# A transformer block on one core: the moving operand of the q, k and up products comes from a copy in which each chunk is one row

### What is the reference?

```python
def reference(x, ...):
    x = x + _layernorm(_attn(_layernorm(x), w_q, w_k, w_v, w_o, gate, memory, memory_norm))
    x = x + _layernorm(_ffn(_layernorm(x), W_up, W_down, W_q, keys, down_embed, up_embed))
    return x
# in _attn:  q = h @ w_q.T;  k = h @ w_k.T;  v = h @ w_v.T; then chunks of 128 tokens with a running state
# in _ffn:   dense = silu(h @ W_up.T) @ W_down.T, with W_up 1024 x 256
#            sim = product keys of h @ W_q.T;  h @ down_embed.T weighs the chosen of 1024 experts
```

### What was edited?

Two new buffers hold each tile's two chunks as contiguous rows, [128, 2, 2, 128]. ACT fills them by one copy a tile and layer norm, from the third tile on: the `xn2` copy ahead of the eviction of the memory product, the `xn1` copy ahead of that of y. The q, k and up products of those tiles read the copy; their stationary sides are as before. v, route and down go on reading `xn1T` and `xn2T`.

```diff
+        xn1_even, xn2_even = (sb(n, [P, 2, DC, P]) for n in ("xn1_even", "xn2_even"))
...
+        def xn1_moving(t, c):
+            return xn1T[:, t % 2, :, c] if t < EARLY else xn1_even[:, t % 2, c, :]
+
+        def xn2_moving(t, c):
+            return xn2T[:, t % 2, :, c] if t < EARLY else xn2_even[:, t % 2, c, :]
...
+                    wait(pe, s_xn2_even, t[10] + 1 - EARLY)
                     wait(pe, s_state_ready, t[10] + 2, KEPT)
...
                         last = product(u_ps[1][:, k * P:(k + 1) * P], DC, lambda c: wupT[:, c, ic * P:(ic + 1) * P],
-                                       lambda c: xn2T[:, t[10] % 2, :, c])
+                                       lambda c: xn2_moving(t[10], c))
...
                         last = product(u_ps[0][:, k * P:(k + 1) * P], DC, lambda c: wupT[:, c, ic * P:(ic + 1) * P],
-                                       lambda c: xn2T[:, t[10] % 2, :, c])
+                                       lambda c: xn2_moving(t[10], c))
...
                     moved(pe, s_xn1_blocks_in, t[7], BLOCKS, TILES, EARLY)
+                    wait(pe, s_xn1_even, t[7] + 1 - EARLY)
...
-                            last = product(qk_ps[:, col:col + P], DC, lambda c: w[:, c, ec * P:(ec + 1) * P], lambda c: xn1T[:, t[7] % 2, :, c])
+                            last = product(qk_ps[:, col:col + P], DC, lambda c: w[:, c, ec * P:(ec + 1) * P], lambda c: xn1_moving(t[7], c))
...
# ACT
+                if t[9] is not None and t[9] >= EARLY:
+                    act.wait_ge(s_route_scores_in_psum, t[9] + 1)
+                    wait(act, s_up_0_in_psum, t[9] - 1)
+                    nc.scalar.copy(xn2_even[:, t[9] % 2, :, :], xn2T[:, t[9] % 2, :, :].rearrange("p n c -> p c n")).then_inc(s_xn2_even, 1)
                 if t[7] is not None:
...
+                if t[5] is not None and t[5] >= EARLY:
+                    moved(act, s_xn1_blocks_in, t[5], BLOCKS, TILES, EARLY)
+                    wait(act, s_qk_in_psum, t[5] - 1)
+                    nc.scalar.copy(xn1_even[:, t[5] % 2, :, :], xn1T[:, t[5] % 2, :, :].rearrange("p n c -> p c n")).then_inc(s_xn1_even, 1)
                 if t[12] is not None:
                     act.wait_ge(s_y_in_psum, t[12] + 1)
```

More of the change, by code:

```diff
@@ L186, in sandwich_kernel @@
         s_ue_cent = sem("up_embed_centred")
+        s_xn1_even = sem("xn1_chunks_ready")
+        s_xn2_even = sem("xn2_chunks_ready")
         s_last_ps = sem("last_weights_turned")
```

### Where does the old version spend its time?

The page is one execution under the profiler, slowest core; times in us unless marked ns, Lnnn a source line. Parts: engine busy times, 40 slices in busy tenths (PEclk is TensorE's granted clock), DMA queues, the critical chain, the costliest instruction groups (busy, mean ns, idle before and its releaser), DMA issues.

```text
span 2858.4 us, 48065 instructions
## 1 busy us (share of the span) xinstructions
PE 2829.4 (99%) x14724; PEld 2294.9 (80%) x14724; DVE 2424.2 (85%) x6125; ACT 2525.0 (88%) x3618; POOL 2055.1 (72%) x2460
## 2 busy tenths in 40 slices
PE   8899999999999999999999999999999999999999
PEld 6688788878888888888788878888888788788877
DVE  5888888888888888888888888888888888888886
ACT  5888998899888989888998898888989888998997
POOL 3677777777777777777777777777777777777674
PEclk9999999999999999999999999999999999999999
DMA  4576667766766766676667766666767676667664
GB/s 120 140 174 166 166 172 172 167 169 169 170 165 170 171 168 167 169 173 167 165 172 173 167 168 170 168 166 170 171 168 167 169 173 166 167 171 171 151 152 120
DMA packets 450053, 471.58 MB, mean 165 GB/s; under 512 B 234883, under 2 KB 384516, under 8 KB 449796
## 3 DMA queue, kind: packets, MB, share of 16 engines
q0 software_dynamic: 52832, 199.77, 36.1%
q1 hardware_dynamic: 396964, 268.74, 31.1%
HBM read 137.37 MB, written 131.20 MB: 94 GB/s over the span
## 4 chain that ended last, share of the span: by engine, by line
PE 95%; ACT 1%; DVE 1%; issue 1%; POOL 1%; DMA 1%; SPq 0%; POOLq 0%; DVEq 0%; ACTq 0%
PE banks L684 89%; PE banks L828 4%; PE banks L810 2%; POOL sums L532 0%; DMA g_parts<-w_way 0%; DVE w_blocks L1117 0%; DVE prob L1109 0%; DMA wexp<-wexp 0%; ACT prob L979 0%; PE banks L619 0%; PE banks L627 0%; PE banks L641 0%; DMA w_way<-w_blocks 0%; PE banks L661 0%; PE banks L698 0%
## 5 line engine op out<-in xcount | busy, mean ns | idle before, releaser
L532 POOL TENSOR_TENSOR sums<-scores 128x1024 f32<-128x1024 f32 x512 | 1002.3, 2037 | 76.0 <-ACT scores L1018 76.0
L518 POOL TENSOR_TENSOR rstd<-var_eps,minus_half 128x1 f32<-128x1 f32 x512 | 501.9, 980 | 43.0 <-ACT y_sq L928 15.3
L684 PEld LDWEIGHTS banks<-xn2T,wupT 128*128 128x128 f32 x4096 | 484.0, 188 | 9.4 <-DVE state L1171 3.0
L684 PE MATMUL banks<-xn2T,wupT 128*128 128x128 f32 x4096 | 486.2, 274 | 2.1 <-DVE state L1171 2.1
L684 PE MATMUL banks<-deT,xn2T 128*128 128x512 f32 x1024 | 484.4, 596 | 2.4 <-DVE picked L1064 2.0
L684 PE MATMUL banks<-ue,gT 128*128 128x256 f32 x2048 | 462.8, 379 | 0.3 <-ACT gT L957 0.3
L684 PE MATMUL banks<-wdownT,hT 128*128 128x256 f32 x2048 | 462.8, 379 | 0.2 <-ACT y_sb L1014 0.2
L684 PEld LDWEIGHTS banks<-wdownT,hT 128*128 128x128 f32 x2048 | 389.0, 190 | 56.8 <-issue 3.0
L684 PEld LDWEIGHTS banks<-ue,gT 128*128 128x128 f32 x2048 | 388.7, 190 | 52.7 <-ACT gT L957 0.7
L570 POOL TENSOR_TENSOR wexp<-wexp,w_last 128x1 f32<-128x1 f32 x127 | 131.6, 1036 | 385.1 <-ACT z_last L1007 385.1
L684 PEld LDWEIGHTS banks<-deT,xn2T 128*128 128x128 f32 x1024 | 191.9, 197 | 130.9 <-issue 121.2
(11 more groups left out here) (162 smaller groups left out, 6661.2 us busy)
## 6 DMA issues: line engine op xcount, KB each, us to landing
wexp<-wexp POOLq DMA_DIRECT2D x127, 1024.0 KB, 9.1
wexp<-wexp POOLq DMA_DIRECT2D x127, 512.0 KB, 4.7
w_way<-w_blocks SPq DMA_DIRECT2D x127, 512.0 KB, 2.6
g_parts<-w_way SPq DMA_DIRECT2D x508, 128.0 KB, 4.9
xn_way<-xn_blocks SPq DMA_DIRECT2D x248, 128.0 KB, 1.8
x_in<-_attn_hidden_states_dram SPq DMA_DIRECT2D x128, 128.0 KB, 2.2
out_dram<-x_out SPq DMA_DIRECT2D x128, 128.0 KB, 1.8
xn1T<-xn_way SPq DMA_DIRECT2D x500, 32.0 KB, 2.2
```

What stands on the lines that cost most here:

```text
L518: return nc.gpsimd.tensor_tensor(rstd[:, n, m:m + 1], var_eps[:, n, m:m + 1], minus_half[:, :], ALU.pow)
L532: return nc.gpsimd.tensor_tensor(sums[:, k, :, :], scores[:, k, 0:XIN].unsqueeze(2).broadcast_to([P, XIN, NKEYS]), scores[:, HEADS + k, :] ...
L684: last = nc.tensor.matmul(out, lhs(c), rhs(c), start=(start and c == 0), stop=(stop and c == chunks - 1))
```

### How fast was the old version?

| what | value |
|---|---|
| median of three runs | 2863.18 us |
| the profiled execution: time, span | 2860.13 us, 2858.4 us |
| PE busy | 2829.4 us (99%), 14724 instructions |
| PE weight loads busy | 2294.9 us (80%) |
| ACT busy | 2525.0 us (88%), 3618 instructions |
| DVE busy | 2424.2 us (85%) |
| GpSimd (POOL) busy | 2055.1 us (72%) |
| granted TensorE clock | 0.998 of full |
| DMA | mean 165 GB/s |

### Faster or slower?

About level: a run takes 0.43% less time than it did.

The changed kernel takes 2849.69 us (median of five runs, 2846.88 to 2852.36), against 2862.65 us for the kernel before in the same comparison (2858.59 to 2863.46). The ratio is 0.9957, 95% interval 0.9944 to 0.9971: 8 to 16 us less.

A forecast was written before the change was run, and what follows sets the result against it. The prediction took PE to bound the kernel: 2863 us before, less 17 for closer q, k and up records, plus 3 for doubt, with the copies absorbed, gives 2849 us, between 2838 and 2867.

The forecast's parts named there:

- PE is the bound, and only denser records pay: PE's groups follow without idle time; the change pays only if a tile's 48 q, k and up records run closer together.
- The distance between starts, not the length of a record, shows the cost: Matmul records on PE last 274 ns with either layout; their starts lie 113.7 ns apart strided in up, 110.8 contiguous in sig.
- The size of that term: Layout gain in q, k and up: 48 x 2.8 ns = 0.13 us a tile, 17 us over 125 tiles.
- the baseline of 110.8 ns: Contiguous distance between record starts, taken from three distances of the sig group (0.607 us), uncertain by some 0.4 ns.
- The doubt that the prediction named: The 2.8 ns might come from up writing eight output ranges where sig writes one, instead of from the layout.
- The discount of 3 us for doubt: 3 us added back to the forecast time in case the 2.8 ns is not due to the layout.
- The copies are absorbed: Two added ACT copies, 0.73 us a tile, fit in ACT's 1.08 us a tile of waiting for the up products.
- The slack of the mix eviction: On ACT, the mix eviction starts some 0.25 us later; 0.3 us remain before PE's state products, so no new PE wait.
- The strongest way to slower: Delayed mix and y evictions make PE wait 0.1 us in each of 128 steps, without layout gain: 2876 us.

### Why was the prediction right, and which term was mis-sized?

**The main cause.** The moving operand of the q, k and up products was read at 8 bytes between elements and is now read from contiguous rows. That shortens the distance between the starts of matmul records: up from 3.64 to 3.57 us a tile, q and k from 1.81 to 1.79, 92 ns over 48 records, 1.9 ns each. Groups that do not read the copy grew by 8 ns, so a step is 85 ns shorter, and over 125 tiles that is 11 us, of a measured 13 us (2862.65 to 2849.69, interval 8 to 16; the profiled spans differ by 10.4). With the same copies, waits and buffers but the old layout in the copy, the kernel took 2860.96 us, as before (ratio 1.0003, 0.9994 to 1.0012).

**PE is the bound, and only denser records pay: right.** The prediction read from the waits of 0.0 us ahead of PE's groups that nothing but PE's own pace counts. After the change PE is idle for 0.12 us of the 1000 between 1000 and 2000 us, and a step is shorter by what the q, k and up groups save (92 ns) less what the v and memory groups grew (8 ns). That growth comes with the layout: v took 865 ns again with the old layout in the copy, and 871 with contiguous rows and no copies.

**The distance between starts, not the length of a record, shows the cost: right for 8 bytes.** Records of 128 columns were 274 ns with either layout, and are 275 after. The prediction took 113.7 ns between starts in the strided up group against 110.8 in the contiguous product of sig with itself (a group of four records), and gave the 2.8 ns to the layout.

**The size of that term: too large.** The step that missed is the baseline of 110.8 ns. By the starts of single records, window 1000 to 2000 us, the sig group has 109.2 ns behind its first record and 111.7 behind the other three; the contiguous up group of the changed kernel has the same, 109.2 once and then 111.7. So a mean over three distances, one of them the short first one, was too low to stand for groups of 32 and 8. The strided q and k groups ran at 113.3 ns, as did most of the strided up group (its first three distances were 116.6, 114.9 and 115.0, the one to q 115.8). That makes 1.9 ns a record in the mean and not 2.8, and 12 us over 48 x 125 records where the prediction had 17; some 1 us of it is lost in the groups that grew. The doubt that the prediction named, that sig writes one output range and up eight, is settled by the same figures: contiguous, both run at 111.7 ns.

**The discount of 3 us for doubt** had no mechanism behind it. It offset about half of what the layout's term had too much and brought the sum to 2849, so that the close hit on 2849.69 is partly luck.

**The copies are absorbed: right in the outcome, wrong in the wait that does it.** They last 0.42 us each instead of the 0.36 of the nearest copy. With the copies and PE's waits for them in place but unread, the kernel took 2860.91 us (ratio to before 1.0002); with the contiguous rows read and not refreshed, so with no copies, 2850.12 us, no less than with them. The prediction had ACT's wait for the up products, 49.8 us over 46 tiles, absorb them; with the copies alone that wait only went to 48.4. ACT had also been waiting for DVE in two places, for the transpose of the weights and for `rden` (13.2 and 8.7 us over the same tiles); with the copies alone 0.3 and 0.2 us are left there. The slack of the mix eviction, which PE needs ahead of the state products, was not used up either: the prediction had it start 0.25 us later with 0.3 us left, and in the step read it moved by 0.04 us, with 0.54 left of 0.58.

**The strongest way to slower** that the prediction named was 0.1 us of PE waiting in each step, from used-up slack, with no gain from the layout. Neither half came: PE was idle for 0.12 us in 46 steps, and the layout did bring its part.

**8 bytes against 16.** The two steps cost very different amounts. Against contiguous rows, 8 bytes cost 1.9 ns in a record of 128 columns, and 23 ns in one of 512 whose stationary side lay at 8 bytes too. With 16 bytes between tokens the q, k and up records followed each other in 228 to 230 ns instead of 113 to 114, and the kernel took 3549.18 us. Only steps of 4, 8 and 16 bytes ran, so the runs show neither where between 8 and 16 bytes the cost jumps nor what makes it.

### What carries over to other kernels?

Where TensorE is busy from end to end, look at the distance between the starts of its records for each layout of the moving operand; here neither the length of a 128-column record (274 ns at 8 bytes, 275 contiguous) nor PE's idle time (0.04 and 0.12 us in 1000) showed what the read at 8 bytes cost, and the distances did (113.3 and 111.7 ns). Take the distance from groups of like length: four records were too few, as the first distance of the contiguous sig and up groups was 2.5 ns shorter than the rest (109.2 against 111.7). The copies that make the moving operand contiguous cost nothing here (ratio 1.0002 with the copies alone), as ACT had waits of 13.2 and 8.7 us in those 1000 that took them up; look for such waits before adding a copy. Even so 8 bytes against 4 was worth only 0.4%, while 16 bytes cost 24%. A constant operand can be laid out contiguous once, at setup: with down_embed at 8 bytes, on records whose stationary side lay at 8 bytes too, this kernel took 0.8% longer.

### What did the runs show of the hardware?

- With the float32 moving operand of the up products at 16 bytes between elements, PE ran at half the pace: 7.31 us for 32 records of 128 columns against 3.64 at 8 bytes and 3.57 contiguous, at a granted clock of 0.998 to 0.999 of full in all three. PE counts as busy for 99% of the span even so (3517.4 of 3541.5 us).
- Contiguous records of 128 columns start 111.7 ns apart, and 109.2 behind the first of the sig group and of the up group; at 8 bytes q and k records start 113.3 ns apart (window 1000 to 2000 us).
- At 8 bytes the cost was small: 1.9 ns in a record of 128 columns, 23 ns in one of 512 (record length 593 to 614 ns there, in the window 1000 to 2000 us). The stationary side of the 512-column records is itself read at 8 bytes, that of the 128-column ones is contiguous; whether that or the length makes the extra was not tried.
- ACT's copy of 128x256 from 8-byte steps into contiguous rows took 415 to 421 ns, from SBUF to SBUF; the same copies with the old layout on both sides took 388 to 399 ns, and that of `v_one` from PSUM 363 ns.
